# Two PSUM banks for the row maxima, four for the scores, and the heads of a tick apart

### What is the reference?

```python
# x: (8, 1024, 256); 16 heads of size 16; all float32
def attn(x):                                   # x is layer-normed
    q, k, v = heads(x @ Wqkv)                  # (b, 16, 1024, 16) each
    q, k = rope(q), rope(k)
    att = where(causal, q @ k.T * D ** -0.5, -inf)
    return concat_heads(softmax(att) @ v) @ Wo + bo
def ffn(x):                                    # x is layer-normed
    gf = sigmoid(mlp3(x.mean(tokens)))         # one number per batch
    for _ in range(3):                         # cycles
        tf = sigmoid(mlp4(x))                  # 256 -> 256 -> 128 -> 64 -> 1, GELU between
        coupling = 0.1 + adaptive_range * (0.7 * gf + 0.3 * tf - 0.5) * 2.0
        x = x + coupling * twist(x)            # twist swaps and negates quarters of the channels
    return x
x = x + attn(layernorm(x))
y = x + ffn(layernorm(x))
```

### Which lines change?

Units now go round among banks 0 and 1, scores among banks 2 to 5, and the network uses 2 to 5 and no longer waits for bank 6. PE used to issue the scores of a tick in two pairs, both ahead of the product with V; now it issues head 0, a quarter of the units, head 1, the product with V, a quarter, head 2, a quarter, the work for bank 7, head 3, and the last quarter. ACT takes what is in bank 7 within the same tick, between the exponentials of heads 2 and 3, where it used to do so at the start of the next tick; its copies for the split into parts (`split`) now stand between heads 0 and 1.

```diff
         def s_bank(n):
-            return 3 + (n - 1) % 3
+            return 2 + (n - 1) % 4
...
             def tick(b, t):                                  # ACT
-                from_bank7(b, t - 1)
...
                 if live(b):
-                    exponentials(b, t)
+                    exponential(b, t, 0)
                 if live(b + NEXT):
                     split(b + NEXT, t)
+                if live(b):
+                    exponential(b, t, 1)
+                    exponential(b, t, 2)
+                from_bank7(b, t)
+                if live(b):
+                    exponential(b, t, 3)
...
-                bank = ps[:, n % 3, 0:w]                     # DVE, max_unit
+                bank = ps[:, n % 2, 0:w]
...
-                if n >= 3:                                   # PE, max_unit
-                    pe.wait_ge(a_free, n - 2)
-                mm(ps[:, n % 3, 0:w], QS[0:ROWS, g, j, i * P:(i + 1) * P],
+                if n >= 2:
+                    pe.wait_ge(a_free, n - 1)
+                mm(ps[:, n % 2, 0:w], QS[0:ROWS, g, j, i * P:(i + 1) * P],
...
-            def scores(b, step, pair):
+            def scores(b, step, h):
...
-                for h in (2 * pair, 2 * pair + 1):
-                    n = exp_at(b, step, h)
-                    if n > 3:
-                        pe.wait_ge(s_free, n - 3)
+                if n > 4:
+                    pe.wait_ge(s_free, n - 4)
...
             def tick(b, t):                                  # PE
...
                 units(share(k, 4, 0))
                 if live(b):
                     scores(b, t, 1)
-                units(share(k, 4, 1))
                 if live(b) and (LAG <= t < F_AT or t >= F_AT + LAG):
                     times_v(b, t - LAG)
                 if live(b + PAST) and t < LAG:
                     times_v(b + PAST, NX + t - LAG)
+                units(share(k, 4, 1))
+                if live(b):
+                    scores(b, t, 2)
                 units(share(k, 4, 2))
                 into_bank7(b, t)
+                if live(b):
+                    scores(b, t, 3)
                 units(share(k, 4, 3))
...
                             if live(b):                      # PE, network
                                 pe.wait_ge(s_free, exp_at(b, F_AT - 1, HG - 1))
-                            if c == 1 and half == 1:
-                                pe.wait_ge(o_free, out_at(b, F_AT - 1) if live(b) else out_at(f, NX - 1))
...
-                            ins = mm(ps[:, 3 + 2 * c + half, :], w1_s[:, t, half * P:(half + 1) * P],
+                            ins = mm(ps[:, 2 + 2 * c + half, :], w1_s[:, t, half * P:(half + 1) * P],
```

More of the change, by code:

```diff
@@ L594, in copy_out, with exponential @@
                 a.activation(osb[:, c * CW:(c + 1) * CW], ps[:, 6, :], ACT.Copy).then_inc(o_free, 1)
-            def exponentials(b, step):
+            def exponential(b, step, h):
                 w = sum(block_w for _, block_w, _ in STEPS[step % NS][1])
[L598 to L604, removed]
+                pair, n = h // 2, exp_at(b, step, h)
+                act.wait_ge(s_mm, n)
+                if h % 2 == 0 and pv_at(b, step, pair) > NP:
+                    act.wait_ge(pv, pv_at(b, step, pair) - NP)
+                a.activation(prob[:, buffer(b, step, pair), h % 2, 0:w], ps[:, s_bank(n), 0:w], ACT.Exp,
+                             scale=float(D) ** -0.5).then_inc(s_free, 1)
             def tick(b, t):
-                from_bank7(b, t - 1)
                 if t <= LAG and live(b + PAST):
@@ L645, in network @@
                     if layer == 1:
-                        a.activation(h1[:, c, half], ps[:, 3 + 2 * c + half, :], ACT.Gelu,
+                        a.activation(h1[:, c, half], ps[:, 2 + 2 * c + half, :], ACT.Gelu,
                                      bias=col[:, B1 + half:B1 + half + 1]).then_inc(f_act, 1)
                     elif layer == 2:
-                        a.activation(h2[:, c], ps[:, 3 + 2 * c, :], ACT.Gelu, bias=col[:, B2:B2 + 1])\
+                        a.activation(h2[:, c], ps[:, 2 + 2 * c, :], ACT.Gelu, bias=col[:, B2:B2 + 1])\
                             .then_inc(f_act, 1)
                     elif layer == 3:
-                        a.activation(h3[:, c, 0:HW], ps[:, 4 + 2 * c, 0:HW], ACT.Gelu,
+                        a.activation(h3[:, c, 0:HW], ps[:, 3 + 2 * c, 0:HW], ACT.Gelu,
                                      bias=col[:, B3:B3 + 1]).then_inc(f_act, 1)
@@ L655, in network @@
                         a.activation(gate[:, c].rearrange("p (q n) -> p q n", q=2),
-                                     ps[:, 3 + 2 * c:5 + 2 * c, 0:HW], ACT.Tanh, bias=half4[:, 0:1],
+                                     ps[:, 2 + 2 * c:4 + 2 * c, 0:HW], ACT.Tanh, bias=half4[:, 0:1],
                                      scale=0.5).then_inc(f_act, 1)
@@ L917, in max_unit @@
                     pe.wait_ge(stk[g], 16 * 2 * len(Q_PARTS) * (n // AB + 1))
-                if n >= 3:
-                    pe.wait_ge(a_free, n - 2)
-                mm(ps[:, n % 3, 0:w], QS[0:ROWS, g, j, i * P:(i + 1) * P],
+                if n >= 2:
+                    pe.wait_ge(a_free, n - 1)
+                mm(ps[:, n % 2, 0:w], QS[0:ROWS, g, j, i * P:(i + 1) * P],
                    KS[0:ROWS, g, j, c * CW:c * CW + w], True, True).then_inc(a_mm, 1)
-            def scores(b, step, pair):
+            def scores(b, step, h):
                 g, (c, blocks) = step // NS, STEPS[step % NS]
-                if step % NS == 0 and pair == 0:
+                n = exp_at(b, step, h)
+                if step % NS == 0 and h == 0:
                     pe.wait_ge(m_st, 48 * (NG * b + g + 1))
-                if exp_at(b, step, pair) == 1:
+                if n == 1:
                     pe.wait_ge(k_ones, 1)
-                if step == F_AT and pair == 0 and live(b + PAST):
+                if step == F_AT and h == 0 and live(b + PAST):
                     pe.wait_ge(f_act, f_at(b + PAST, CYCLES - 1, 4, NC - 1))
-                for h in (2 * pair, 2 * pair + 1):
-                    n = exp_at(b, step, h)
-                    if n > 3:
-                        pe.wait_ge(s_free, n - 3)
[L935 to L938, removed]
+                if n > 4:
+                    pe.wait_ge(s_free, n - 4)
+                for j, w, off in blocks:
+                    ins = mm(ps[:, s_bank(n), off:off + w], KS[:, g, h, j * P:(j + 1) * P],
+                             QS[:, g, h, (c + 1) * CW - w:(c + 1) * CW], True, True)
+                ins.then_inc(s_mm, 1)
             def times_v(b, step):
@@ L1017, in network @@
                             pe.wait_ge(f_act, f_at(f, k, 1, c, t))
-                            ins = mm(ps[:, 3 + 2 * c, :], w2_s[:, t, :], h1[:, c, t], t == 0, t == KT - 1)
+                            ins = mm(ps[:, 2 + 2 * c, :], w2_s[:, t, :], h1[:, c, t], t == 0, t == KT - 1)
                     elif layer == 3:
@@ L1021, in network @@
                         for q in range(2):
-                            ins = mm(ps[F3 * q:F3 * (q + 1), 4 + 2 * c, 0:HW], w3_s[:],
+                            ins = mm(ps[F3 * q:F3 * (q + 1), 3 + 2 * c, 0:HW], w3_s[:],
                                      h2[:, c, q * HW:(q + 1) * HW], True, True)
@@ L1027, in network @@
                             rows = slice(F3 * q, F3 * (q + 1))
-                            ins = mm(ps[:, 3 + 2 * c + q, 0:HW], w4_s[rows, :], h3[rows, c, 0:HW], True, True)
+                            ins = mm(ps[:, 2 + 2 * c + q, 0:HW], w4_s[rows, :], h3[rows, c, 0:HW], True, True)
                     ins.then_inc(f_mm, 1)
```

### What does the profiler show before the change?

One profiled execution on the slowest core, in us unless ns is written; L12 is line 12 of the kernel. 1 busy time (PEld: TensorE's weight loads), 2 busy tenths in 40 slices (PEclk: granted clock), 3 DMA queues, 4 the chain that ended last, 5 costly groups with the idle time before them and its releaser, 6 DMA issues.

```text
span 1932.6 us, 26289 instructions
## 1 busy us (share of the span) xinstructions
PE 1608.3 (83%) x8384; PEld 654.7 (34%) x8384; DVE 1342.0 (69%) x4116; ACT 1032.1 (53%) x2039; POOL 587.6 (30%) x830
## 2 busy tenths in 40 slices
PE   3479888898889888898888988888888988788766
PEld 1133223343234333433234333433234332233232
DVE  3487698768786788768777777867877677566123
ACT  1126555645655556555656466555655456455623
POOL 3444243401642035411643035410534016110210
PEclk9679899999999999999999999999999999899988
DMA  2724726332265044441363134541353323600300
GB/s 84 117 56 80 119 68 95 73 66 56 81 106 99 15 108 81 81 85 26 112 106 69 44 70 97 97 92 18 105 93 73 46 56 90 89 23 1 95 17 22
DMA packets 103035, 140.61 MB, mean 73 GB/s; under 512 B 14192, under 2 KB 66544, under 8 KB 102896
## 3 DMA queue, kind: packets, MB, share of 16 engines
q1 hardware_dynamic: 102896, 138.92, 36.1%
HBM read 87.23 MB, written 50.86 MB: 71 GB/s over the span
## 4 chain that ended last, share of the span: by engine, by line
PE 51%; ACT 19%; DVE 13%; DMA 7%; issue 6%; POOL 3%; SPq 1%; POOLq 0%; ACTq 0%; DVEq 0%
PE ps L832 50%; ACT prob L603 11%; DVE ps L721 5%; DMA QS<-q_parts_dram 3%; DMA recip_dram<-den 2%; ACT raw L660 2%; ACT raw L655 1%; DVE rec L810 1%; DMA rec<-recip_dram 1%; DVE rec L811 1%; DVE oT L815 1%; DVE oT L813 1%; DMA QS<-shp 1%; ACT parts L581 1%; ACT oT L566 1%
## 5 line engine op out<-in xcount | busy, mean ns | idle before, releaser
L721 DVE CUSTOM_DVE_ANT_0 ps<-ps,mask 128x512 f32<-128x512 f32 (+3 forms) x1536 | 826.3, 580 | 367.9 <-PE ps L832 363.9
L603 ACT ACTIVATE prob<-ps 128x512 f32<-128x512 f32 (+1 forms) x1280 | 633.7, 556 | 442.5 <-PE ps L832 440.5
L832 PE MATMUL ps<-QS,KS 99*128 99x512 bf16 (+3 forms) x1536 | 425.6, 342 | 168.1 <-ACT prob L603 136.5
L832 PE MATMUL ps<-KS,QS 96*128 96x512 bf16 (+3 forms) x1536 | 452.2, 343 | 84.3 <-DVE mx L721 60.2
L508 POOL TENSOR_SCALAR_AFFINE_SELECT prob<-prob 128x256 f32<-128x256 f32 (+1 forms) x384 | 202.4, 528 | 981.1 <-ACT prob L603 980.2
L832 PE MATMUL ps<-prob,V 128*32 128x512 f32 (+3 forms) x3072 | 318.4, 502 | 5.4 <-POOL prob L508 5.4
L832 PEld LDWEIGHTS ps<-KS,QS 96*128 96x128 bf16 x1536 | 146.4, 100 | 433.1 <-DVE mx L721 271.8
L832 PEld LDWEIGHTS ps<-QS,KS 99*128 99x128 bf16 x1536 | 140.0, 100 | 435.1 <-ACT prob L603 341.6
L721 DVE DVE_READ_ACCUMULATOR2_ANT mx<- 128x1 f32 x1536 | 216.6, 141 | 0.2
L832 PE MATMUL ps<-oT,w_s 128*128 128x512 f32 x384 | 190.3, 619 | 0.0
L832 PE MATMUL ps<-prob,w_s 64*128 64x256 f32 (+2 forms) x576 | 158.0, 475 | 8.5 <-ACT prob L652 4.6
(11 more groups left out here) (83 smaller groups left out, 1389.4 us busy)
## 6 DMA issues: line engine op xcount, KB each, us to landing
KS<-k_parts_dram SPq DMA_DIRECT2D x192, 128.0 KB, 6.8
QS<-q_parts_dram SPq DMA_DIRECT2D x192, 128.0 KB, 7.4
q_parts_dram<-parts SPq DMA_DIRECT2D x32, 384.0 KB, 2.9
k_parts_dram<-parts SPq DMA_DIRECT2D x32, 384.0 KB, 2.9
heads_dram<-osb SPq DMA_DIRECT2D x24, 512.0 KB, 3.5
xn<-in_x SPq DMA_DIRECT2D x8, 1024.0 KB, 8.1
res<-in_x SPq DMA_DIRECT2D x8, 1024.0 KB, 6.9
out_y<-res SPq DMA_DIRECT2D x8, 1024.0 KB, 8.3
```

The lines of the kernel that those rows point to most:

```text
L603: a.activation(prob[:, buffer(b, step, pair), h % 2, 0:w], ps[:, s_bank(n), 0:w], ACT.Exp, scale=float(D) ** -0.5).then_inc(s_free, 1)
L721: v.tensor_tensor_reduce(out=bank, in0=bank, in1=mask[:, off:off + w], scale=1.0, scalar=NEG, op0=ALU.add, op1=ALU.max, accum_out=mx[:, g ...
L832: return t_.matmul(dst, lhsT, rhs, start=first, stop=last)
```

### How long did it take before?

| what | value |
|---|---|
| median of 3 runs | 1939.58 us (1934.9 to 1940.56) |
| the profiled execution | 1934.34 us, span 1932.6 us |
| PE busy | 1608.3 us (83%) |
| DVE busy | 1342.0 us (69%) |
| ACT busy | 1032.1 us (53%) |
| GpSimd (POOL) busy | 587.6 us (30%) |
| mean granted PE clock | 0.953 of full speed |
| chain that ended last | PE 51%, ACT 19%, DVE 13%, DMA 7%, issue 6%, POOL 3% |

### What did the forecast say?

PE was taken to bound the kernel, with only its idle time to be won. 110 us off for exponentials and 60 to 65 us back for units made about 45 us faster: 1895 us, range 1845 to 1955 us.

### What happened to the run time?

Run time went up by 1.7%.

The changed kernel took 1973.12 us (median of 4 runs, 1964.45 to 1978.69) against 1940.07 us before in the same comparison: 1.0167 times the time before, 95% interval 1.012 to 1.0213. It is slower, and 1895 us had been forecast. The profiled execution has a span of 1969.4 us.

What follows compares the result with a forecast made beforehand.

Steps and rivals of the forecast that it cites:

- What bounds the kernel: In the steady part: PE, busy 184.3 of 210 us, bounds it; only its 26 us standing still can be won.
- The gain on exponentials: PE's waits ahead of scores: four banks and spread heads take 100 to 120 of 136.5 us off the path.
- The loss on units: PE's waits for DVE with two unit banks, in the network and elsewhere: 60 to 65 us given back.
- the quarters of the units stand further apart: In the ticks: feeds DVE more evenly, making up for part of the lost bank; DVE waits grow 40 to 50 us.
- strongest way to the other side: PE stops behind units finding both banks taken; 271.8 us of weight-load waits become idle: about 1970 us; slower had 0.21.
- The bursts in the network: Third unit behind a layer-1 product waits for the first: 0.4 us, some six times in seven networks, 15 us.

### Why was the prediction wrong?

**The main cause.** The change takes one PSUM bank of three from the units, and PE, which goes through its list in a fixed order, then stops behind units whose bank DVE hasn't freed. It is shown in both orders of work. The kernel before with two unit banks instead of three, and nothing else, took 2039.8 us, 1.052 times the 1940 us before. The new order of work with the old three and three banks took 1861.4 us, 0.961 times the time before; with a unit bank taken from it 1993.4 us; with that bank then added to the scores, which is the change itself, 1973.1 us. So the order wins about 75 us, the lost unit bank costs about 130 us on top of it, and the fourth score bank gives back 16 to 20 us: the change was 33 us slower. (The kernel before ran at 1937 to 1944 us in the different comparisons; by the ratios to it the three are -76, +124 and -16 us, which make 32.)

**What bounds the kernel: right in the main.** It was said that PE bounds it and that only the time in which PE stands still can be won. In the changed kernel the loss is mostly such time: PE's idle time grew by 27.8 us and its busy time by 9.0 us (1608.3 to 1617.3). But "no more" than that was wrong: of the 72.1 us by which the span of the fastest kernel (the new order with the old banks) is shorter, 41.1 are idle time of PE and 31.0 are busy time, for the same matmuls.

**The gain on exponentials: right in size, half wrong in its source.** The prediction took 100 to 120 us of 136.5 off PE's idle time for exponentials; 119.9 went (16.6 us are left). It credited four score banks and the spread heads together. The runs part them: with spread heads and three score banks 35.6 us were left, and with four score banks and the old order, beside two unit banks, 10.2 us. Either does nearly all of it, so the second is worth little: the fourth score bank 16 to 20 us of time in the new order, 86 us in the old one. The change paid a unit bank for something that the order had already bought.

**The loss on units: the step that failed.** The prediction gave back 60 to 65 us for the lost unit bank; by the ratios it cost 124 us. (Its parts, 15 us in the networks and 40 to 50 us elsewhere, make 55 to 65.) Outside the networks it let PE's idle time for DVE grow by 40 to 50 us; there it went from 35.0 to 129.5 us, 94.5 us more (over the whole span from 60.2 to 188.0 us, 127.8 more). The reason given, that the quarters of the units stand further apart in the new order and so make up for part of the lost bank, isn't borne out. The new order alone, with three unit banks, already raised the idle time for DVE over the whole span from 60.2 to 93.3 us; and taking the third bank added 99.5 us to it in the new order (to 192.8 us), against 72.3 us in the old one. That DVE has only 68% of its time busy doesn't help: that is an average, and PE stops at each unit whose bank is not yet free. The prediction named this as its strongest way to the other side, in which the 271.8 us that PE's weight loads waited for DVE become true idle time of PE, and priced it at 1970 us; that is what happened, at 1973 us.

**The bursts in the network: named, and under-priced.** Where three units follow a product of the network, the third now waits. The prediction took 0.4 us (0.72 us of DVE less 0.34 us of a matmul) and 15 us in all, and the seven networks grew by 48.0 us, from 53.6 to 60.3 us or more each. The missing part is the way from PE to DVE: in the burst that was looked at, DVE starts 0.41 us after the first unit's matmul (876.00 against 875.59 us) and reads the maximum out at 876.62, for 0.14 us, and PE's third unit starts 0.06 us after that. One bank's round trip is 1.23 us, not 0.72, and the product behind the burst came 0.80 us later. If all six bursts of a network lost as much, that would be 4.8 us of the 6.7 per network (an estimate; the idle time of PE before the third unit was 0.64 us in this burst and 0.40 to 0.64 us in the six of the fourth network). With the same number of units dealt as 2, 2, 2, 1 instead of 3, 2, 2, 0 the networks fell to 55.6 us, 4.7 us less, and the whole kernel took 1941.1 us, 28 to 32 us less: this one burst, from a table laid out for three banks, is about as much as the whole measured difference, and without it the change is within 0.5% of the time before. The Trainium skill, in Perfetto Trace Analysis, section Tensor Engine Instruction, says that a matmul's semaphore update leaves only when PSUM has acknowledged the bytes, later than the modelled end in the profile; the 0.41 us between the two starts, for a matmul shown at 0.38 to 0.39 us, agree with a release no earlier than that, and no run here tells the acknowledgement from the other parts of the way.

**Where no units are made** the change gained as forecast for the scores: the last ticks of the kernel, scores without units, fell from 93.4 to 82.3 us. The ticks between networks fell from 1007.3 to 986.1 us, but the new order with the old banks had them at 954.4 us, so there too the new banks eat 32 of 53 us. The stretch up to the first network, which makes the units of the first batch and most of the second's, lost 21.0 us; with the order alone it gained 12.5 us.

**What was not foreseen, and what stays open.** PE's new idle time of 24.1 us ahead of the product with V, for ACT's copy of bank 6, is real, but it isn't the main cause: the fastest kernel has 20.8 us of it, and with the product moved one quarter later it fell to 14.5 us while the kernel took 1988.9 us. Open is why, with the new banks, the new order is 15 to 20 us slower than the old one (1973.1 against 1953.6 us) when with the old banks it is 75 us faster. Of the 19.3 us between the two spans 16.5 lie in the ticks between networks, where PE's idle time is 21.3 us longer in the new order, 16.3 us of it for that copy. The idle time for DVE over the span is nearly the same in both (188.0 and 192.0 us). That makes the copy the likeliest reason, but it isn't shown; the run that moved the product can't settle it, since it also moved the units.

PE's granted clock has a share that wasn't looked for. Its mean was 0.953 before and 0.941 in the changed kernel. In the traces it stands at one of two levels, 0.5 or 1.0 of full speed (1.2 and 2.4 GHz): at the lower one a 128x512 float32 matmul of the projection started 0.85 us after the last, at the upper one 0.43 us. PE was busy at the lower level for 120.5 us before and for 164.7 us after the change. If all of that had run at the upper level it would have taken half, so the clock can account for at most 22 of the 33 us (an estimate, and an upper bound). Most of the difference lies up to the first network, where PE was busy at the lower level for 48 us before and 55 us with the new order alone, and for 67 to 83 us in every run with two unit banks. So the lower clock came along with the lost bank; no run parts it from the waits. It overturns none of the larger steps: with the new order and the old banks the time at the lower level is 151.9 us and the kernel still wins 75 us, and taking the unit bank there raised it to 186.0 us, which is at most 17 of about 130 us. With the new banks the old order has 161.2 us, so the clock doesn't explain why the new order is slower there. But of the 16 to 20 us of the fourth score bank up to 11 may be clock, and of the 12 to 16 us that the moved product seemed to cost, up to 13 (191.2 us at the lower level).

### What carries over to other kernels?

Before a buffer is moved from one queue to another, ask what else removes the wait that it is to remove: here a new order of the same work took 101 of 136.5 us of it with the old banks, and the bank moved on top bought some 20 us and cost some 130. Price the loss of a buffer by the round trip of one buffer as the timeline shows it (start of the producer to the start of the next producer in that buffer, 1.23 us here), not by the consumer's busy time, and look for every place that issues as many at once as there were buffers: tables tuned for three must be dealt again for two. The Trainium skill, in Perfetto Trace Analysis, section Optimization Strategy, says that a gap that repeats on the engine that should be saturated can mean too little PSUM for the next tile; the third unit of a burst, with 0.64 us of idle PE before it in the burst that was looked at, is such a gap, and the runs with two and three banks agree.

### What did the runs show of the hardware?

A reduction on DVE began 0.41 us after the start of the 96x512 matmul that feeds it, though that matmul is shown at 0.38 to 0.39 us, and the next matmul into the freed bank 0.06 us after the reading of the maximum ended. PE's busy time isn't fixed by its work: for the same 8384 matmuls it was 1577.3 us in the fastest kernel and 1665.1 us in the slowest. Part of that is overlap: three 96x512 matmuls in a row covered 0.81 us, and 0.60 and 0.39 us when the third came later. Part can be the clock: PE was busy at the lower level for 151.9 us in the fastest kernel and for 178.7 us in the slowest. A comparison of idle times alone therefore understates what a stall costs.
